# A mixer-and-experts kernel on one core: the first tile moved ahead of the set-up, the expert weights' preparation spread over 8 slots with the bias row inside the load, and five product buffers for three

## The chip, the cores and the metric

The kernel runs on 1 core of a Trainium2 chip. Its time is device time in microseconds (us) for one execution. The time before is the median of 3 runs; a profile of one execution comes with it. TensorE (PE) multiplies matrices and writes to PSUM, VectorE (DVE), ScalarE (ACT) and GpSimd (POOL) do elementwise work, and SyncE (SP) issues most DMAs.

## The reference

One layer of two parts on x of 8 sequences x 1024 tokens x 128 channels. Each part is added to its input, and what is added is normalized. The first part is a linear attention with a decay for each of 16 heads of 8 channels:

```python
xx = pad(x by one token)[:, :T] - x
r, k, v = (x + xx * maa_r) @ Wr.T, (x + xx * maa_k) @ Wk.T, (x + xx * maa_v) @ Wv.T
g = gelu((x + xx * maa_g) @ Wg.T, approximate=False)
w = exp(-exp(time_decay))                    # one decay for a head, u = time_faaaa
...
y = (r @ k) * Wmat @ v + r @ state * wb       # Wmat[i, j] = w ** (i - j - 1) below the diagonal, u on it
state = ws * state + k * wk @ v
out = groupnorm(y) * g @ Wo.T
```

The second part is a mixture of experts: a shared expert and 8 routed ones, of which each token takes its top 2:

```python
shared = new_gelu(xf @ Wfc_s + bfc_s) @ Wproj_s + bproj_s
gate = the top 2 of softmax(xf @ Wr), scaled to sum 1
routed = sum over e of (new_gelu(xf @ Wfc[e] + bfc[e]) @ Wproj[e] + bproj[e]) * gate[:, e]
```

with 128 -> 512 -> 128 channels in each expert.

## The kernel before

The 8192 tokens go in 16 tiles of 512. Work is laid out on a clock of slots: every engine has its own loop `for z in SLOTS` (365 slots), and a stage of tile t is written at slot 16 t + Z_STAGE, so a new tile enters every 16 slots while older ones are in later stages. A slot is an order and not a time: each engine works its list in order and waits on semaphores.

The stages of the first part, in slot order: statistics of x (`a_stats`, DVE), their reciprocal root (`a_rstd`, POOL), the negated mean (`nmr`, DVE), normalized x and its high half (`a_xn`, ACT), the low half (`a_xl`, DVE), the transposes to `xta` (`a_xT`, two DMA transposes on SP), the projections (`a_prj`, four quarters and then the gate `a_g`, PE), their copies to `rkv` (`a_ev`, ACT), the decayed keys and receptances `kend` and `rpow` (`a_kr`, POOL), and the matmuls of the state (`a_KV`, `a_rT`, `a_int`, PE; `a_kvm`, `a_state`, DVE). Then come eight head pairs p: a product `kv` = k x v (`a_kv`, POOL), a matmul with the decay matrix `toep` (`a_toep`, PE), and a product and two sums (`a_prod`, DVE). `y` is put together (`a_y`, DVE), squared (`g_sq`, ACT), its group norm is worked out by 13 small dependent operations (`g_chain`) and applied (`g_yn`, both DVE), and then y is transposed (`b_ynT`, PE), gated (`b_zz`) and multiplied by Wo (`b_o`). On PE, `b_ynT` of tile t stands ahead of `a_KV` of tile t+1.

The second part: x after the first part is normalized (`b_xst`, `b_xrs`, `b_xn2`, `b_xl`), transposed (`b_xT`, SP), routed (`b_lg`, PE; `route`, `place`, DVE), and its rows are scattered to DRAM by expert (`scatter`, eight indirect DMAs from POOL). Tiles form 5 groups of 2, 4, 5, 4 and 1. When a group is full, `blocks` (DVE) works out the table `tbl` of its 128-row blocks, and `a_toep` of the second head pair waits for it, since both use one PSUM bank. Expert work is 16 shared units (S) and 42 routed units (X) of 512 rows, written into the slots of a list; a unit takes four slots of hidden matmuls (`fc`), the gelu on ACT, four slots of output matmuls (`proj`), an eviction and a store. The first X unit is at slot 80. When a group's X units are stored, POOL gathers its tokens' two rows (`gather`, eight indirect DMAs for a tile), DVE combines them, ACT squares, POOL takes the root, DVE adds, and SP stores (`f_store`).

Each of the 9 experts' weights is loaded (`w_load`, three DMAs on SP: the 128 rows of Wfc, its last row broadcast, Wproj), the last row is subtracted (`w_sub`, POOL), then the bias row is loaded over row 127 (`w_bias`, SP), ACT makes the scaled high half (`w_fc_hi`, two operations) and centres Wproj (`w_proj`), and POOL makes the low half (`w_low`). One expert takes 6 slots from slot 4 on. Loads go into two buffers, so `w_load(i+2)` waits for `w_low(i)`.

Before the slots stands a set-up: parameters in, six transposes on PE, ACT copies them out, makes the decays with 16 exponentials (`toep`), and DVE centres V's weights, the bias rows and Wo, and makes the mixed weights `wm`.

## Time and profile before

| what | value |
|---|---|
| median of 3 runs | 955.59 us (949.15 to 959.75) |
| the profiled execution | 951.84 us, of which the span of the core is 950.1 us |
| PE busy | 760.9 us, 80% |
| DVE busy | 583.0 us, 61% |
| POOL busy | 530.2 us, 56% |
| ACT busy | 426.9 us, 45% |
| mean granted TensorE clock | 0.928 of full speed |

All times in the sections below are from the profiled execution, counted from the start of its span. The difference between 951.84 and 950.1 us lies around the span. Busy shares are averages over stages that differ: the views by stretch tell which engine is full where.

### The profile page before, as it was taken

Reading aid. Unit: us, or ns where it says so; the run is one execution under the profiler, and the core shown is the slowest. Engines: PE = TensorE matmul, PEld = TensorE weight load, DVE = VectorE, ACT = ScalarE, POOL = GpSimd, SP = SyncE. Lnnn points to the kernel's source line nnn. Section 1 sums busy time; section 2 is a strip of 40 time slices with the busy share of each in tenths; the row PEclk is TensorE's granted clock in tenths of the full one; section 3 lists DMA queues with packets and bytes.
Section 4 is the critical chain, followed back from the end, with each engine's and each line's share of the span. In section 5 each row is a group of like instructions: output and inputs, shape, how many; then the busy total and the mean of one; then the engine's idle time right before and its main releaser. Section 6 shows DMA issues by size and latency. Waiting matters only on the chain.

```text
span 950.1 us, 20547 instructions
## 1 busy us (share of the span) xinstructions
PE 760.9 (80%) x6068; PEld 598.0 (63%) x6068; DVE 583.0 (61%) x1769; ACT 426.9 (45%) x1053; POOL 530.2 (56%) x594
## 2 busy tenths in 40 slices
PE   1366766778989999898999899899998999988400
PEld 1244443566868767585878677687777888777400
DVE  3388886987778878487977768466874221021132
ACT  3645654444454445455454445445443533433111
POOL 4356564656366465757655455837572744452773
PEclk9898887989999999999999999999999999999765
DMA  6543634336153333615344133515233444354441
GB/s 194 163 133 112 167 130 169 108 102 197 57 159 123 115 104 100 182 46 139 100 125 129 62 94 83 138 34 123 79 102 87 118 112 107 82 134 118 107 113 41
DMA packets 171805, 108.98 MB, mean 115 GB/s; under 512 B 94243, under 2 KB 145579, under 8 KB 171702
## 3 DMA queue, kind: packets, MB, share of 16 engines
q1 hardware_dynamic: 163510, 90.86, 33.6%
q0 software_dynamic: 8192, 16.79, 6.2%
q8 instruction: 58, 0.95, 0.4%
q14 instruction: 45, 0.37, 0.2%
HBM read 24.22 MB, written 63.96 MB: 93 GB/s over the span
## 4 chain that ended last, share of the span: by engine, by line
PE 44%; SPq 16%; DVE 13%; issue 10%; POOL 6%; DMA 5%; ACT 4%; POOLq 0%; ACTq 0%; DVEq 0%
PE bank L1218 43%; SPq L426 9%; POOL yg L614 4%; DMA xTt<-xhl 2%; DVE prod L902 2%; DVE y L912 2%; SPq L440 2%; SPq L405 1%; DMA yg<-in_L_ffn_bfc 1%; SPq L396 1%; SPq L389 1%; DVE asg L1001 1%; DMA rows<-yw 1%; DVE gtm L937 1%; POOL frs L535 1%
## 5 line engine op out<-in xcount | busy, mean ns | idle before, releaser
L1218 PE MATMUL bank<-wexp,hid 128*128 (+1 forms) x1856 | 272.9, 291 | 0.0
L1218 PEld LDWEIGHTS bank<-wexp,hid 128*128 128x128 f32 x1856 | 228.5, 194 | 16.1
L735 ACT ACTIVATE hid<-bank 128x512 f32<-128x512 f32 x232 | 136.3, 595 | 176.1 <-PE bank L1218 163.9
L1218 PE MATMUL bank<-kv,toep 128*128 128x256 f32 x512 | 144.5, 408 | 22.8 <-DVE prod L902 10.3
L614 POOL DMA_INDIRECT yg<-rows,slots x128 | 125.3, 979 | 62.9 <-issue 37.2
L1218 PE MATMUL bank<-xX,wexp 128*128 128x128 f16 x2016 | 146.8, 221 | 14.1 <-ACT hid L735 12.3
L573 POOL TENSOR_TENSOR kv<-rkv 128x512 f32<-128x512 f32 x128 | 136.3, 1080 | 19.3 <-PE bank L1218 19.1
L597 POOL DMA_INDIRECT rows<-xhl,slots x128 | 125.9, 984 | 37.6 <-issue 36.4
L1218 PEld LDWEIGHTS bank<-xX,wexp 128*128 x2016 | 130.4, 99 | 24.1 <-issue 17.4
L1218 PEld LDWEIGHTS bank<-kv,toep 128*128 128x128 f32 x512 | 93.1, 200 | 40.5 <-issue 22.0
L902 DVE TENSOR_TENSOR prod<-bank,rkv 128x512 f32<-128x512 f32 x128 | 87.2, 681 | 20.3 <-PE bank L1218 18.2
L911 DVE TENSOR_REDUCE y<-prod 128x32 f32<-128x256 f32 x128 | 79.1, 618 | 5.4
L1093 DVE SCALAR_TENSOR_TENSOR acc<-yg,gk,acc 128x128 f32<-128x128 f32 x128 | 35.0, 347 | 70.4 <-DMA acc<-shared 45.9
L1218 PE MATMUL bank<-xTt,wexp 128*128 128x512 f16 x192 | 55.9, 402 | 27.3 <-DMA xTt<-xhl 16.9
L912 DVE TENSOR_REDUCE y<-prod 128x32 f32<-128x256 f32 x128 | 77.7, 607 | 0.0
L1218 PE MATMUL bank<-wa_lo,xta 128*128 128x384 f16 x128 | 43.7, 341 | 29.7 <-DMA xta<-xha 20.7
L741 ACT ACTIVATE yw<-bank 128x512 f32<-128x512 f32 x58 | 34.6, 597 | 70.2 <-PE bank L1218 55.5
L1218 PE MATMUL bank<-wa_hi,xta 128*128 128x384 f16 x256 | 65.6, 340 | 0.0
L1218 PE MATMUL bank<-wexp,onesr 64*128 (+1 forms) x232 | 52.8, 228 | 12.2 <-ACT yw L741 8.3
L1218 PEld LDWEIGHTS bank<-wexp,onesr 64*128 64x128 f16 x232 | 21.5, 93 | 62.4 <-issue 53.2
L533 POOL TENSOR_SCALAR ave<-amv 128x4 f32<-128x4 f32 x16 | 3.1, 192 | 94.4 <-DVE amv L861 94.1
L658 ACT ACTIVATE rkv<-bank 128x384 f32<-128x384 f32 x64 | 30.5, 488 | 54.1 <-PE bank L1218 52.4
(183 smaller groups left out, 1061.4 us busy)
## 6 DMA issues: line engine op xcount, KB each, us to landing
rows<-zeros SPq DMA_DIRECT2D x138, 256.0 KB, 2.6
rows<-yw SPq DMA_DIRECT2D x168, 64.0 KB
shared<-yw SPq DMA_DIRECT2D x64, 64.0 KB
acc<-shared SPq DMA_DIRECT2D x16, 256.0 KB, 3.1
out<-ob SPq DMA_DIRECT2D x16, 256.0 KB, 2.5
xres<-in_L_attn_x SPq DMA_DIRECT2D x7, 512.0 KB, 7.2
xX<-rows SPq DMA_TRANSPOSE x168
yg<-in_L_ffn_Wfc SPq DMA_DIRECT2D x8, 256.0 KB, 2.7
```

What stands on the lines that cost most here:

```text
L426: sp.dma_start_transpose(dst[:, b], rows_of[g][bass.ds(v, P), :].bitcast(F16))\
L573: pool.tensor_tensor(kv[n % 3][:, :].rearrange("p (f n m) -> p f n m", n=N, m=N), k.unsqueeze(3).to_broadcast([P, 2 * Q, N, N]), v.unsquee ...
L597: pool.indirect_dma_start(out=rows_of[g].bitcast(F16), out_offset=bass.IndirectOffsetOnAxis(ap=slots[:, 2 * Q * u + i:2 * Q * u + i + 1], ...
L614: pool.indirect_dma_start(out=yg[u % 2][:, P * i:P * (i + 1)], out_offset=None, in_=rows_of[g], in_offset=bass.IndirectOffsetOnAxis(ap=slo ...
L658: return act.activation(o, i, ACT.Copy, scale=scale)
L735: act.activation(hid[:, n % 2, j, :], bkF[j % 2][:, :], ACT.Gelu_apprx_tanh, scale=FC_DESCALE)\
L741: act.activation(yw[n % 2][:, :], bkP[:, :], ACT.Copy, scale=PROJ_DESCALE).then_inc(s["y_ev"], 1)
L902: dve.tensor_tensor(prod[n % 2][:, :].rearrange("p (f n m) -> p f n m", n=N, m=N), bkT[n % 2][:, :].rearrange("p (f n m) -> p f n m", n=N, ...
L911: dve.tensor_reduce(y4[:, 2 * p], p5[:, 0], AX.X, ALU.add)
L912: dve.tensor_reduce(y4[:, 2 * p + 1], p5[:, 1], AX.X, ALU.add).then_inc(s["a_red"], 1)
L1093: dve.scalar_tensor_tensor(out=a, in0=yg[u % 2][:, (Q * k + q) * P:(Q * k + q + 1) * P], scalar=gk[:, 2 * Q * u + Q * k + q:2 * Q * u + Q ...
L1218: return pe.matmul(o, lhsT, rhs, start=start, stop=stop, **k)
```

## The change

Set-up: ACT copies the transposed weights out first, V's first of all; `nmr(0)` and `a_rstd(0)` stand ahead of the slots; of the 16 exponentials four stand behind `a_xn(0)`, then comes the copy to `wa_hi`, then the other twelve; POOL masks `toep` in two halves. The centring of the bias rows and of Wo moves on DVE from ahead of the first tile to behind its `a_xl` and the diagonal of `toep`. PE's projections wait for `wa_low` alone and no longer for Wo, the router and the bias rows, which PE awaits at `a_toep` and `b_o`.

Input: only the first 1024 tokens are loaded at the start; the seven loads of 512 KB go from ahead of the slots to one in 32 slots.

Stages: statistics 7 slots earlier, rstd 5, `nmr`, `a_xn` 2, `a_xl`, `a_xT` 1; `a_kv` of pairs 0 to 4 up to 2 slots earlier; `b_xl` one slot later at the head of DVE's slot, so behind `a_y`; `blocks` from slot 47 to 49, so behind the first `a_prod` of the tile two further on; `scatter` 2 slots earlier. The units stay in the same slots; the gathers of tiles 6, 8, 9 and 10 move up by 7 to 12.

Weights: 8 slots for an expert, from slot 6 on; the last `w_low` is at slot 75 (before 54). The load takes rows 0 to 126 of Wfc and puts the bias row on row 127 itself, by a fourth DMA; `w_sub` works on 127 rows. `w_bias` and its wait are gone.

Product buffers: `kv` has 5 buffers for 3.

```diff
-Z_STATS, Z_RSTD, Z_NMR, Z_XN, Z_XL, Z_XT, Z_EDGE, Z_PRJ, Z_G = 0, 1, 2, 3, 4, 5, 7, 8, 12
+Z_STATS, Z_RSTD, Z_NMR, Z_XN, Z_XL, Z_XT, Z_EDGE, Z_PRJ, Z_G = -7, -4, 0, 1, 3, 4, 6, 8, 12
-Z_KR, Z_RT, Z_KVM, Z_ST, Z_INT, Z_KV, Z_TOEP, Z_RS, Z_Y = 13, 14, 15, 16, 17, 14, 15, 16, 24
+Z_KR, Z_RT, Z_KVM, Z_ST, Z_INT, Z_TOEP, Z_RS, Z_Y = 13, 14, 15, 16, 17, 15, 16, 24
+Z_KV = (14, 14, 15, 15, 16, 17, 18, 19)
-Z_XST, Z_XRS, Z_XN2, Z_XL2, Z_XT2, Z_LG, Z_ROUTE, Z_RANK, Z_PLACE = 36, 37, 38, 40, 41, 44, 45, 46, 47
-Z_SCAT = 54
-PREP0, PREP_STEP = 4, 6
+Z_XST, Z_XRS, Z_XN2, Z_XL2, Z_XT2, Z_LG, Z_ROUTE, Z_RANK, Z_PLACE = 36, 37, 38, 41, 41, 44, 45, 46, 47
+Z_BLOCKS, Z_SCAT = 49, 52
+PREP0, PREP_STEP = 6, 8
...
-        kv = [sb(f"kv{i}", [P, TOK]) for i in range(3)]
+        KB = 5
+        kv = [sb(f"kv{i}", [P, TOK]) for i in range(KB)]
...
             def w_load(i):
...
-                sp.dma_start(w_fc[i % 2], wfc[e] if e < E else wfc_s).then_inc(s[f"w_in{i % 2}"], 16)
+                sp.dma_start(w_fc[i % 2][0:P - 1, :], src[0:P - 1, :]).then_inc(s[f"w_in{i % 2}"], 16)
...
+                sp.dma_start(w_fc[i % 2][P - 1:P, :], bfc[e:e + 1, :] if e < E else bfc_s.rearrange("(a c) -> a c", a=1))\
+                  .then_inc(s[f"w_in{i % 2}"], 16)
...
-            def w_bias(i):
-                e = E if i == 0 else i - 1
-                sp.wait_ge(s["w_sub"], i + 1)
...
-            w_load(0)
-            w_load(1)
-            for b in range(1, B):
-                sp.dma_start(xd[:, b, :, :], xv[:, b, :, :]).then_inc(s[f"x_in{b + 1}"], 16)
             for z in SLOTS:
+                for b in range(1, B):
+                    if z == 32 * b - 20:
+                        sp.dma_start(xd[:, b, :, :], xv[:, b, :, :]).then_inc(s[f"x_in{b + 1}"], 16)
...
-                for i in range(EXP):
-                    if z == PREP0 + PREP_STEP * i + 1:
-                        w_bias(i)
-                    if z == PREP0 + PREP_STEP * i + 5 and i + 2 < EXP:
+                if z == Z_XT:
+                    w_load(1)
+                for i in range(EXP - 2):
+                    if z == PREP0 + PREP_STEP * i + 7:
                         w_load(i + 2)
...
-                past(pool, "a_toep", n - 2)
+                past(pool, "a_toep", n - KB + 1)
...
-                    if z == PREP0 + PREP_STEP * i + 2:
+                    if z == PREP0 + PREP_STEP * i + 5:
                         w_low(i)
...
-                act.wait_ge(s[f"w_row{i % 2}"], 16 * (i // 2 + 1))
+                act.wait_ge(s["w_sub"], i + 1)
...
+            for i in (V_, R_, K_, G_):
+                act.wait_ge(s["setup_t"], 5)
+                copy(wst[:, i, :], (bkA, bkB, bkC, bkT0)[i][:, 0:C]).then_inc(s["setup_ev"], 1)
...
-            for h in range(H):
-                act.activation(toep[:, h, :], ebar, ACT.Exp, scale=lwb[:, h:h + 1]).then_inc(s["toep_e"], 1)
...
                 if z == Z_XN:
+                    decays(range(HP // 2))
                     act.wait_ge(s["wmix"], 2)
                     copy(wa_hi[:, :, :, :], wm, W_SCALE).then_inc(s["wa_ev"], 1)
+                    decays(range(HP // 2, H))
...
                     if z == PREP0 + PREP_STEP * i + 1:
+                        w_proj(i)
+                    if z == PREP0 + PREP_STEP * i + 3:
                         w_fc_hi(i)
...
                     place(u)
-                    if u in LAST:
-                        blocks(LAST.index(u))
+                u = tile_at(z, Z_BLOCKS)
+                if u in LAST:
+                    blocks(LAST.index(u))
...
-            pe.wait_ge(s["set_a"], 4)
-            pe.wait_ge(s["setup_ev"], 6)
             for z in SLOTS:
...
                 if z == Z_PRJ:
-                    pe.wait_ge(s["late_lo"], 4)
+                    pe.wait_ge(s["setup_ev"], 5)
+                    pe.wait_ge(s["wa_low"], 1)
```

## Rows read from the trace of the kernel before

**Rows 1.** The page's 40 slices of the span, busy tenths of PE and DVE

```profile
PE   1366766778989999898999899899998999988400
...
DVE  3388886987778878487977768466874221021132
```

**Rows 2.** Busy time by stretch: tile starts on PE, steady state, tail; columns as headed

```profile
core 0: us, PE busy (x) PEld busy (x) DVE busy (x) ACT busy (x) POOL busy (x), PEclk, DMA share, GB/s
31.40:64.20 32.80, 19.67 (x79) 12.74 (x80) 19.43 (x46) 18.32 (x58) 20.11 (x18) 0.87 0.36 113
...
140.30:182.10 41.80, 30.57 (x160) 21.49 (x161) 32.59 (x98) 15.85 (x42) 21.67 (x25) 0.79 0.32 110
182.10:225.00 42.90, 34.60 (x250) 26.39 (x248) 38.30 (x103) 20.31 (x45) 25.04 (x28) 0.92 0.50 163
...
400.00:500.00 100.00, 93.20 (x778) 73.73 (x777) 82.98 (x258) 52.60 (x124) 62.70 (x70) 1.00 0.37 104
...
900.00:950.10 50.10, 4.77 (x35) 4.02 (x35) 13.32 (x48) 5.59 (x33) 28.91 (x33) 0.59 0.31 85
```

**Rows 3.** Timeline of the first 32 us: start, us, engine line op, idle before

```profile
11.72 4.76 ACT L785 ACTIVATE toep<-hid,lwb 128x128 f32<-128x128 f32 x16
...
21.02 1.34 DVE L1130 TENSOR_REDUCE hid<-xX 64x9 f32<-64x1152 f32 x1
...
24.45 1.65 ACT L664 ACTIVATE xn<-xres,anm,ars 128x128 f32<-128x128 f32 x4 [7.00 <-DVE anm L865]
...
26.66 1.04 ACT L658 ACTIVATE wa_hi<-hid 128x1024 f16<-128x1024 f32 x1
...
27.50 2.62 SPq L405 DMA_TRANSPOSE xta<-xha  x2
...
31.47 0.48 PE L1218 MATMUL bank<-wa_lo,xta 128*128 128x384 f16 x1 [20.65 <-DMA xta<-xha]
```

**Rows 4.** Who waited for whom between 30 and 225 us: total, times, longest

```profile
POOL wexp L548 <- ACT yg L658: 49.6, 8, 13.2
ACT wexp L658 <- DMA yg<-in_L_ffn_bfc: 29.8, 8, 7.8
```

**Rows 5.** Timeline of ACT and POOL around the weights, tiles 0, 1 and 3

```profile
42.00 0.63 ACT L658 ACTIVATE wexp<-yg 128x512 f16<-128x512 f32 x1 [3.18 <-DMA yg<-in_L_ffn_bfc]
...
44.47 1.05 POOL L559 TENSOR_TENSOR kend<-rkv,wend 128x512 f32<-128x512 f32 x1
...
68.40 0.63 ACT L658 ACTIVATE wexp<-yg 128x512 f16<-128x512 f32 x1 [7.75 <-DMA yg<-in_L_ffn_bfc]
...
69.60 0.85 ACT L658 ACTIVATE rkv<-bank 128x384 f32<-128x384 f32 x2
...
74.50 1.05 POOL L559 TENSOR_TENSOR kend<-rkv,wend 128x512 f32<-128x512 f32 x1 [2.35 <-ACT rkv L658]
...
136.62 0.63 ACT L658 ACTIVATE wexp<-yg 128x512 f16<-128x512 f32 x1 [7.13 <-DMA yg<-in_L_ffn_bfc]
```

**Rows 6.** Timeline of small DVE operations of `g_chain` beside POOL's run of products

```profile
74.52 1.10 DVE L937 TENSOR_TENSOR gtm<-gsq,gve 128x64 f32<-128x64 f32 x1
...
148.78 5.86 DVE L937 TENSOR_TENSOR gtm<-gsq,gve 128x64 f32<-128x64 f32 x1
...
190.91 5.63 DVE L934 SCALAR_TENSOR_TENSOR gsq<-grs 128x64 f32<-128x64 f32 x1
```

**Rows 7.** Groups by line: POOL's products, DVE's statistics, low halves

```profile
L573 POOL TENSOR_TENSOR kv<-rkv 128x512 f32<-128x512 f32 x128 | 136.3, 1080 | 19.3 <-PE bank L1218 19.1
...
L856 DVE BATCH_NORM_STATS2 ast<-xres 128x6 f32<-128x128 f32 x64 | 13.8, 276 | 0.0
...
L861 DVE BATCH_NORM_AGGREGATE amv<-ast 128x2 f32<-128x6 f32 x64 | 5.7, 149 | 0.0
```

**Rows 8.** DMA view of 60 to 80 us: GB/s of all 16 engines in 40 slices

```profile
GB/s 0 0 0 185 78 43 209 10 94 225 344 165 101 140 253 359 419 406 356 266 37 0 0 33 0 0 0 0 0 66 184 393 250 95 162 284 396 411 397 373
```

**Rows 9.** Timeline around the table of the second group, at tile 7

```profile
325.37 2.04 PE L1218 MATMUL bank<-kv,toep 128*128 128x256 f32 x4 [2.06 <-DVE tbl L1080]
```

**Rows 10.** Timeline of the tail: POOL's first gather of the fourth group, its last

```profile
877.40 0.95 POOL L614 DMA_INDIRECT yg<-rows,slots  x1 [15.96 <-DMA rows<-yw]
...
934.17 0.97 POOL L614 DMA_INDIRECT yg<-rows,slots  x1 [0.30 <-issue]
```

More of the change, by code:

```diff
@@ L646, in _ @@
                     gather(u, part)
-                if z == 1:
-                    pool.wait_ge(s["toep_e"], H)
-                    pool.affine_select(out=toep[:, :, :], in_=toep[:, :, :], compare_op=ALU.is_ge, fill=0.0,
-                                       base=-1, pattern=[[0, H], [1, P]], channel_multiplier=-1)\
+                if z in (2, 3):
+                    half = slice((z - 2) * HP, (z - 1) * HP)
+                    pool.wait_ge(s["toep_e"], half.stop)
+                    pool.affine_select(out=toep[:, half, :], in_=toep[:, half, :], compare_op=ALU.is_ge, fill=0.0,
+                                       base=-1, pattern=[[0, HP], [1, P]], channel_multiplier=-1)\
                         .then_inc(s["toep_m"], 1)
+                if z == 5:
+                    pool.wait_ge(s["rest_in"], 16 * 2)
+                    pool.tensor_tensor(wrt[:, :], wrt[:, :], wrtb[:, :], ALU.subtract).then_inc(s["r_sub"], 1)
         @block.scalar
@@ L783, in _, with decays @@
             act.activation(wend[:, :], lwb[:, 0:H], ACT.Exp, scale=pidx[:, 1:2]).then_inc(s["set_a"], 1)
[L784 to L794 removed]
+            def decays(heads_of):
+                for h in heads_of:
+                    act.activation(toep[:, h, :], ebar, ACT.Exp, scale=lwb[:, h:h + 1]).then_inc(s["toep_e"], 1)
             b_view = wexp[0:64, :].rearrange("p (e f) -> p e f", f=E_STEP)[:, :, BIAS:BIAS + C]
@@ L1120, in _ @@
             dve.wait_ge(s["set_d"], 4)
+            nmr(anm, amv, ars, "a_rs", "a_nmr", 0)
             dve.wait_ge(s["setup_ev"], 5)
@@ L1148, in _ @@
                 t = tile_at(z, Z_NMR)
-                if t is not None:
+                if t:
                     nmr(anm, amv, ars, "a_rs", "a_nmr", t)
@@ L1160, in _ @@
                                              op0=ALU.mult, op1=ALU.subtract).then_inc(s["late_lo"], 1)
-                    dve.wait_ge(s["toep_m"], 1)
-                    for h in range(H):
-                        dve.scalar_tensor_tensor(out=toep[:, h, :], in0=ident[:, :], scalar=lwb[:, H + h:H + h + 1],
-                                                 in1=toep[:, h, :], op0=ALU.mult, op1=ALU.add)\
-                           .then_inc(s["toep_d"], 1)
                 u = tile_at(z, Z_X1)
@@ L1174, in _ @@
                     nmr(xnm, xmv, xrs, "b_xrs", "b_nmr", u)
-                u = tile_at(z, Z_XL2)
-                if u is not None:
-                    b_xl(u)
                 u = tile_at(z, Z_ROUTE)
```

109 lines of the change are left out of this document (59 added, 50 removed).

## The prediction, made before the change was run

> **What bounds the kernel now.** Start with the 40 slices [rows 1]: PE is at 9 tenths from about the tenth slice to the 37th, below that at both ends. So there are three stages, and each has its own limit. The view by stretch [rows 2] gives them sizes. From 31.4 us, where PE starts the projections of tile 0, the next tiles start at 64.2, 99.5, 140.3, 182.1 and 225.0 (five stretches, of which three are shown); no routed unit is there yet, PE is busy for 20 to 35 us of each 33 to 43, and DVE for 33 and 38 us of the last two. I call this the ramp: chains through several engines bound it, with DVE near full at its end. From 225 us on PE is busy for 93 us of 100 [rows 2]: PE bounds, and what another engine saves there is worth nothing by itself. The tail: POOL waits 15.96 us for the fourth group's last stored rows, gathers from 877.4 us without a pause, five tiles of eight gathers, and the last begins at 934.17 [rows 10]; in the last 50 us PE is busy for 4.77 us [rows 2]. So the end is the moment when PE has finished group four, plus some 73 us that the change leaves alone (the same slots for tiles 11 to 15). Whatever brings PE sooner into its full stage moves the end by as much.
>
> Last, the waits of the ramp [rows 4]: ACT waited 29.8 us in 8 times for the bias row, POOL 49.6 us for ACT behind it. They tell where the ramp's chains are held.
>
> **The first tile.** Before: ACT makes 16 exponentials from 11.72 to 16.5 us and only then copies the weights out; DVE centres the bias rows (21.02, 1.34 us, and as much again) and others; `xn` starts at 24.45 after 7.00 us idle, the transposes are issued at 27.50, and PE starts at 31.47 [rows 3]. After: parameters are in at 7.7 us as before, and PE's transposes, four copies, DVE's centring and the root on POOL (about 1.2 us) put `nmr(0)` near 11; `xn` starts when ACT is through its small copies, 12. Then 1.65 for `xn`, 0.65 and 0.7 for the halves, 2.6 for the transposes and 1.4 to landing (27.50 + 2.62 to 31.47, [rows 3]): 19 us. ACT has meanwhile four exponentials at 0.30 (4.76 / 16), `wa_hi` 1.04, twelve exponentials 3.6, and then expert 0's `w_proj`, 2.7 us, which stands ahead of the first copy of `rkv`: from 14.2 that makes 23. The copies (0.49 each) with `w_fc_hi` (1.3) between end near 27, so `kend(0)` starts at 27.5 where it was at 44.47 [rows 5]: minus 17. If all these overlap well it is 25, if ACT's set-up holds the copies 31: minus 14 to minus 19. `toep` is no new end: its second half is masked by 21 us and DVE's sixteen diagonal operations end by 24, ahead of the first `a_toep` near 31, and the bias rows and Wo fit behind them before the first `kvm`.
>
> **The bias row.** It is loaded behind `w_sub` and, on SP, behind three loads of 256 KB; ACT waited 3.18, 7.75 and 7.13 us for it [rows 5], and behind that wait stood the copies of `rkv` (69.60, though their matmuls were done near 66.5) and, in tiles 2 and 3, the copies, the square and the edge that PE waits for. The first wait is in the 17 us. Of the other 26.6 us most overlap with DVE's products, which are the longer chain. I take minus 8 (minus 3 to minus 14).
>
> **Statistics earlier.** Four at 0.276 and four at 0.149 are 1.1 us net of overlap [rows 7] that stand now between `kvm` and the state's sums on DVE, and will stand where DVE waits for the square. In four ramp tiles: minus 4 (0 to minus 5). In the full stage PE hides it: 0.
>
> **Scatter earlier, contention.** In tiles 3 and 4 the eight scatters held POOL until 149.4 and 191.3 us, some 2.6 us past the last copy of `rkv`, and one DVE operation of normally 0.23 us took 5.86 and 5.63 us, through the whole run of `kend`, `rpow` and three `kv` [rows 6]. With the scatter two slots up, `g_chain` may be through sooner: minus 5 (0 to minus 11).
>
> **Five buffers.** They remove PE's waits for `kv` (3.6 us in the ramp) but lengthen POOL's run at the head of a tile from five to seven operations, by 2 x 1.08 us [rows 7], exactly beside `g_chain`, whose result PE awaits ahead of `a_KV`. In tile 1 each operation of `g_chain` beside the run took about 1.0 us for 0.23 [rows 6]. With the copies no longer late, `kend` starts some 3 us behind y instead of 6.5, so more of the chain falls beside the run. I take plus 6 over tiles 1 to 4 (0 to plus 15).
>
> The Trainium skill ("SBUF — State Buffer", Who interferes with whom) says that a DVE operation with two SBUF inputs and a GpSimd operation that reads SBUF exclude each other for a whole instruction. The 1.10 us agree with that; the 5.86 us do not follow from one instruction of 1.08 us, they are five in a row.
>
> **The weights.** Nine preparations cost what they did (ACT 4 us, POOL 2.4 us each), but three of them now fall in tiles 3 and 4, where DVE is fullest: plus 3 (0 to plus 6). The last is at slot 75, the first X unit at 80, behind several us of PE work: 0.
>
> **The load of 127 rows.** No row shows such a shape. The near bound is the load of 128 rows, which lands in about 2.7 us; the far one is that it goes no faster than one of the 16 DMA engines: 419 GB/s in the best slice [rows 8] is 26 GB/s each, 254 KB take 9.9 us, and what SP issues next ends behind it on that engine. The w_sub of each load is nine slots away, so this alone is hidden; `b_xT` of tiles 0 and 1 stands four slots (some 9 us) behind a load, and PE waits for it. Taken between the ends: plus 2 (0 to plus 7).
>
> **The full stage.** `blocks` goes behind one `a_prod` (1.9 us) and the state's sums, and PE's second `a_toep` waits for it: 2.06 us of wait before [rows 9] become about 4.9. This happens at tiles 3, 7 and 12; at 3 DVE is the bound and it costs nothing. Plus 5.6 (2 to 7). `b_xl` behind `a_y` starts 0.6 us later in front of a wait of PE: five times, plus 2 (0 to 3). The seven input loads in SP's list and the gathers of tiles 8 to 10 twelve slots earlier lie beside PE work: 0 (0 to plus 4).
>
> **The sum.** -17 -8 -4 -5 +6 +3 +2 +5.6 +2 = -15.4 us on the profiled execution: 951.84 - 15.4 = 936. The median of the runs lies 3.8 us above the profiled one, a quarter of the forecast's gain.
>
> **The rivals.** (A) The ramp gives all: ends taken the good way for the first five terms (-19 -12 -5 -8 +2) and half the cost behind, +8: 951.8 - 34 = 918 to 926. For it speaks that ACT's waits are long and many; against it that DVE is at 38 of 43 us in the last ramp tile. (B) The 127-row load is slow as above: beside `b_xT` also the first tile's transposes land behind it (2.5 us), and weights are late for ACT once or twice: plus 9 in place of plus 2: 943. The Trainium skill ("DMA: Bandwidth & Descriptors", Why a DMA increments its semaphore by 16 and not by 1) says that a hardware-queue DMA runs on the largest number of engines up to 16 that divides the slowest dimension, and gives one engine for 127 partitions; by that rule the far bound holds. (C) The ramp is bounded by DVE and POOL after the first tile, so the later terms vanish and tiles 1 to 4 give back part of the 17 us: about 949. (D) Slower: POOL's longer run starves `g_chain`, in every tile. The two starved operations lasted as long as five POOL operations; seven make 7.9 us, and if in the full stage only the extra 2.2 us reach PE in 11 tiles (24 us) and in the ramp 5 us in four (20 us): 936 + 44 - 11 = 969. It decides from about 2 us a tile on. Against it: in the full stage the chain ends before `kend` starts, and medians of its operations are 0.23 us. That the change doesn't do what it says is no rival of size: all moves are in the lists.
>
> **How the numbers follow.** Forecast 0.47 (its own range 928 to 944), A 0.22, B 0.15, C 0.08, D 0.06, others 0.02. The range, 914 to 950, holds all but D, the low end of A and a part of C. A measurement of this kernel tells about 1% from no change. Faster by over 1%: nearly all of the forecast and A, a third of B, 0.74. Within 1%: the rest of B, C, a little of the forecast, 0.19. Slower: D and others, 0.07.
>
> **What would show it.** PE's first projection at 18 to 22 us and `kend(0)` at 25 to 31 (the first term). No wait of ACT on a bias row. PE's start of tile 5 near 202 us (225 - 23). Where `g_chain` lies beside POOL's run, DVE operations of 1 us or more in tiles 1 to 4. The full stage as long as before plus 4 to 10 us, with PE waiting for `tbl` 4 to 5 us twice. Tail unchanged. The prediction fails if the ramp's tiles take as long as before (then C), or if PE's waits per tile grow in the full stage (then D).

## The result, and the profile of the changed kernel

The change makes the kernel **slower**: 1006.31 us (median of 4 runs, 1003.24 to 1009.24) against 956.39 us (4 runs), a ratio of 1.053 with a 95% interval of 1.046 to 1.060. The forecast was 936 us. The profiled execution took 1003.24 us, of which the span is 1001.4.

The page of the changed kernel, busy tenths in 40 slices and the granted clock, to be laid beside [rows 1]:

```profile
PE   2755846399999759897989696999898696999530
...
PEclk9897978699999879999999797999899897999855
```

Before, PE stood at 8 or 9 tenths from the tenth slice to the 37th. Now it is at 3 in the eighth (175 to 200 us), at 5 in the 15th, and at 6 in the 23rd, 25th, 32nd and 34th: PE stops for up to 11.3 us at a time in the middle of what was its full stage. Whom it waits for, over the whole span (engine and tile, releaser: us in total, times, longest), first before and then after:

```profile
PE bank L1218 <- DMA xTt<-xhl: 16.9, 7, 3.5
...
PE bank L1218 <- DVE tbl L1080: 7.7, 3, 2.9
```

```profile
PE bank L1226 <- DMA xTt<-xhl: 57.3, 9, 11.3
...
PE bank L1226 <- DVE tbl L1085: 19.3, 3, 7.3
```

So the wait for `xTt`, the transpose of the FFN input that SP issues in `b_xT`, has grown by 40 us, and the wait for the table by 12. The time of each tile says where they fall. The table has the start of `gT` on ACT, once a tile, in us; the kernels in the last three columns come below.

```
tile   before    changed (minus before)   xT first    both mends   best
1       75.61     59.55  (-16.1)            60.69       60.60       59.96
2      111.73    103.07  ( -8.7)           104.04       97.15       93.89
3      148.34    147.35  ( -1.0)           148.71      135.46      135.90
4      191.84    204.69  (+12.9)           193.16      183.02      177.55
5      238.54    242.47  ( +3.9)           231.79      221.47      215.77
7      313.62    317.64  ( +4.0)           307.88      297.53      290.89
8      356.01    375.76  (+19.8)           353.81      343.65      334.65
9      400.31    416.28  (+16.0)           394.76      384.61      381.63
12     526.35    553.44  (+27.1)           530.52      520.49      509.81
13     571.58    614.62  (+43.0)           580.81      570.78      555.78
15     667.16    705.52  (+38.4)           671.48      661.44      646.63
span   950.1    1001.4   (+51.3)           958.3       946.8       925.1
```

Three things are to be seen. Tiles 0 and 1 are 14 and 16 us early, about as forecast. Tiles 2 and 3 give that back, 7.4 and 7.7 us. And the tiles 4, 8 and 13 come 13.8, 15.7 and 16.0 us later against before than the tile ahead of each, and the tail adds 12.9; the other tiles of the full stage lose less (10 to 12 together 11.1 us). The three follow the last tiles of the groups (1, 5 and 10) by three, and when they are projected, SP issues `b_xT` of the tiles 2, 6 and 11; behind tile 14, the last of the fourth group, the same place lies in the tail.

The queue of SP around tile 6's `xTt`, by which tile 8 is held, before and after (start, us it took to issue, SPq line, operation):

```profile
346.64 1.24 SPq L413 DMA_TRANSPOSE xTt<-xhl  x1
...
354.27 10.79 SPq L426 DMA_TRANSPOSE xX<-rows  x8
```

```profile
358.00 10.78 SPq L424 DMA_TRANSPOSE xX<-rows  x8
368.89 1.24 SPq L411 DMA_TRANSPOSE xTt<-xhl  x1
```

And PE after, with its busy time by stretch (columns: stretch, us, PE busy, granted clock, DMA share, GB/s):

```profile
371.81 1.44 PE L1226 MATMUL bank<-xTt,wexp 128*128 128x512 f16 x3 [9.96 <-DMA xTt<-xhl]
```

```profile
338.00:354.00 16.00, 14.38 (x119) 1.00 0.48 125
354.00:370.00 16.00, 7.85 (x54) 0.85 0.17 42
370.00:386.00 16.00, 12.98 (x94) 0.83 0.54 164
```

The eight loads of the group's first two routed units now stand in front of the transpose. They wait for the group's last scatters (POOL, up to 356), take 10.8 us to issue, and only then SP comes to `xTt`, for which PE has been waiting. PE's pause costs a little more behind itself: the granted clock was 1.00 (2.4 GHz) from 338 to 354 us and 0.83 in the 16 us from 370 on, a mean of stretches at that level and at the lower one of 1.2 GHz.

The second loss is in SP's queue too, at every load of weights in tiles 0 to 4. Before (first fence, 256 KB as 128 rows) and after (254 KB as 127 rows), each with what is issued behind it:

```profile
84.76 0.34 SPq L372 DMA_DIRECT2D yg<-in_L_ffn_Wfc  x1
85.14 0.44 SPq L374 DMA_DIRECT2D acc<-in_L_ffn_Wfc  x1
```

```profile
80.78 0.38 SPq L367 DMA_DIRECT2D yg<-in_L_ffn_Wfc  x1
81.21 4.60 SPq L368 DMA_DIRECT2D acc<-in_L_ffn_Wfc  x1
...
90.55 3.44 SPq L411 DMA_TRANSPOSE xTt<-xhl  x1
```

SP stands still for 4.7 us in the median behind each such load (3.7 to 7.9 in eight), and PE could begin on the transpose issued at 90.55 only 8.9 us later, where the median from issue to landing is 2.8. ACT also waited 9.3 us, once, for a Wproj that stands in the queue behind such a load.

### The profile page after: what moved, and what is told of

The parts are those of the page before. It is cut to its first block, busy times and chain, and to the rows that moved or that the text cites. A ratio compares the mean times of both kernels' runs of the same rounds, so it can differ in the third digit from the quotient of the medians.

```text
span 1001.4 us, 20549 instructions
## 1 busy us (share of the span) xinstructions
PE 773.1 (77%) x6068; PEld 604.7 (60%) x6068; DVE 613.6 (61%) x1769; ACT 424.7 (42%) x1053; POOL 538.0 (54%) x595
## 4 chain that ended last, share of the span: by engine, by line
PE 44%; DVE 16%; issue 13%; SPq 12%; POOL 7%; DMA 6%; ACT 2%; POOLq 0%; DVEq 0%; ACTq 0%
PE bank L1226 43%; SPq L424 6%; DMA xTt<-xhl 4%; POOL yg L610 4%; POOL rows L593 2%; DVE prod L907 2%; DVE y L917 2%; SPq L438 1%; DVE asg L1006 1%; DVE gk L1022 1%; SPq L368 1%; DVE state L897 1%; DMA yg<-rows,slots 1%; DVE xha L876 1%; DVE y L916 1%
## 5 line engine op out<-in xcount | busy, mean ns | idle before, releaser
L1226 PE MATMUL bank<-wexp,hid 128*128 (+1 forms) x1856 | 278.0, 294 | 0.0
L1226 PEld LDWEIGHTS bank<-wexp,hid 128*128 128x128 f32 x1856 | 233.1, 197 | 16.4
L569 POOL TENSOR_TENSOR kv<-rkv 128x512 f32<-128x512 f32 x128 | 138.6, 1106 | 76.3 <-PE bank L1226 76.2
L1226 PE MATMUL bank<-kv,toep 128*128 128x256 f32 x512 | 147.0, 416 | 37.9 <-DVE tbl L1085 19.3
L593 POOL DMA_INDIRECT rows<-xhl,slots x128 | 129.9, 1015 | 35.2 <-issue 35.2
L1226 PEld LDWEIGHTS bank<-kv,toep 128*128 128x128 f32 x512 | 95.7, 205 | 56.1 <-issue 40.5
L1226 PE MATMUL bank<-xTt,wexp 128*128 128x512 f16 x192 | 58.6, 419 | 69.4 <-DMA xTt<-xhl 57.3
L1226 PEld LDWEIGHTS bank<-xTt,wexp 128*128 128x128 f16 x192 | 16.8, 103 | 84.2 <-issue 53.7
L989 DVE MAX8 top<-bank 128x8 f32<-128x8 f32 x64 | 6.3, 160 | 91.1 <-PE bank L1226 87.4
```

What stands on the lines that cost most here:

```text
L569: pool.tensor_tensor(kv[n % KB][:, :].rearrange("p (f n m) -> p f n m", n=N, m=N), k.unsqueeze(3).to_broadcast([P, 2 * Q, N, N]), v.unsque ...
L593: pool.indirect_dma_start(out=rows_of[g].bitcast(F16), out_offset=bass.IndirectOffsetOnAxis(ap=slots[:, 2 * Q * u + i:2 * Q * u + i + 1], ...
L1226: return pe.matmul(o, lhsT, rhs, start=start, stop=stop, **k)
```

## The experiments

Unless said otherwise, times are medians, and the ratio is to the kernel before in runs on the same chip (952.7, 951.9, 952.4, 953.7 and 953.8 us in the five sets).

**1. The transpose ahead of the loads.** In SP's list, within a slot:

```
+                if tile_at(z, Z_XT2) is not None: b_xT(u)
                 for k in LOAD_AT.get(z, ()):
                     x_load(k)
                 for n in STORE_AT.get(z, ()):
                     y_store(n)
-                if tile_at(z, Z_XT2) is not None: b_xT(u)
```

> Base is the changed kernel (1006). One edit: in a slot of SP's list, the FFN transpose b_xT comes ahead of the loads of the routed units (x_load), nothing else. Theory Q (queue order): moving the scatters two slots up also moved the first x_loads of each group to the very slot of b_xT, and ahead of it in SP's list; they wait for the group's last scatters, and PE waits for the transpose behind them. In the trace the tiles 4, 8 and 13 came 13.8, 15.7 and 16.0 us later against the kernel before, of which the next tile gave back 8.9, 3.8 and 3.7, and the end another 13. Expected by Q: 42 us less, 964 (955 to 975), and PE's waits for xTt from tile 4 on fall from 10 us each to 3 or less. Rival P (the longer run of products on POOL delays scatters and state): under 10 us less, 997 or more. Rival L (the load of 127 rows on one DMA engine is what delays the transposes): 1000 or more, since the transposes still stand behind the loads.

Measured: 961.91 us, ratio 1.011 (1.009 to 1.013): 44.4 us less, by moving three lines. PE's wait for `xTt` is 11.7 us in 2, both in the ramp. The queue theory holds, to 2 us.

**2. The load of 127 rows in two.**

```
-    sp.dma_start(w_fc[i % 2][0:P - 1, :], src[0:P - 1, :])
+    for a, b in ((0, 112), (112, P - 1)):
+        sp.dma_start(w_fc[i % 2][a:b, :], src[a:b, :])
```

> Base is the changed kernel (1006). One edit: each load of 127 rows of Wfc is two DMAs, of 112 and of 15 rows. Theory L: the load of 127 rows goes over one DMA engine, holds what SP issues behind it by 4 us and makes the transposes of tiles 0 to 2 land 9 us after their issue; tiles 2 and 3 came 7.4 and 7.7 us later than before. Expected by L: SP's next issue back to about 0.4 us, landing of xTt near 3 us, 12 to 15 us less, 991 to 994. If L alone made the whole loss it would be 956. Rival (the ramp's tiles are late for another reason, the products on POOL or the bias operations on DVE): no more than 4 us less, 1002 or more.

Measured: 998.08 us, ratio 1.048 (1.047 to 1.050), 8.2 us less. SP's issue behind the load, first with one DMA and then with two (ns min/median/max of eight):

```profile
L368 SPq DMA_DIRECT2D acc<-in_L_ffn_Wfc x8: 3662/4708/7904, 20.8 to 141.9; - x8
```

```profile
L369 SPq DMA_DIRECT2D acc<-in_L_ffn_Wfc x8: 359/380/436, 18.6 to 134.9; - x8
```

The same 254 KB no longer hold the queue: it was the shape, not the bytes. Tiles 2 and 3 come 6 and 11 us earlier than in the changed kernel. Of the 11 us, 8.1 are left at tile 4, where the stall of experiment 1 is still in place.

**3. Both.**

> Base is the changed kernel (1006). Both edits: b_xT ahead of x_load in the slot, and the load of 127 rows as 112 and 15. Q and L together: 42 + 14 us less, 950 (940 to 960). If the two losses cover for each other (a tile that is late from one waits less for the other): 960 to 970. If neither holds: 1000 or more.

Measured: 950.60 us, ratio 0.9985 (0.9955 to 1.0015): the two add up, the load being worth 11.3 us once the stall is gone. With that the kernel is level with the one before, where the forecast had 15 us of gain.

**4. Three product buffers** (`KB = 3`, `Z_KV` 14 to 21, one a slot), in the changed kernel as it is.

> Base is the changed kernel (1006). One edit: three product buffers instead of five, with the products at the slots of the kernel before. Q and L: the time stays within 6 us, 1000 to 1012. Rival P (the longer run on POOL, and POOL's waits for PE with all products behind it, 76.2 us in the trace of the changed kernel against 19.1, make the loss): 20 us or more less, 986 or below.

Measured: 995.52 us, ratio 1.044 (1.041 to 1.048), 10.8 us less. Between the theories: a third loss, of middle size.

**5. The same with both mends.**

> Base is the kernel with both mends (b_xT first, load of 112 and 15 rows), 950.6, 947 in its profile. One edit: three product buffers at the slots of before. With the stalls in place three buffers gave 11 us. In that trace tiles 10, 11 and 12 took 42.4, 44.8 and 41.9 us against 44.9, 48.7 and 43.5 with five, 8 us together; in tiles 4, 5 and 8 three buffers took 2.5 more. Theory K (five products ahead on POOL delay kend, rpow and the roots of the next tiles): 6 to 10 us less, 941 to 945. Rival (the 11 us were a different length of the stalls): within 3 us, 948 to 953.

Measured: 935.41 us, ratio 0.983 (0.978 to 0.988): 15.2 us less than experiment 3, more than either theory had.

**6. `blocks` back in slot 47**, on experiment 3.

> Base is the kernel with both mends, 950.6. One edit: blocks in slot 47 behind place, as before, not in slot 49. PE waited for tbl 19.2 us in 3 against 7.7 in the kernel before. Theory T: each microsecond of that wait is on the path, 9 to 12 us less, 939 to 942. Rival: what blocks then delays on DVE (a_kvm, a_state, two products) makes PE wait as much elsewhere, within 3 us of 950.6; the prediction's number was 5.6 us, 945.

Measured: 945.01 us, ratio 0.992 (0.989 to 0.996): 5.6 us less. PE's waits for `tbl` fell from 19.2 us to 9.8; of the 9.4 us somewhat more than half reached the end.

**7. Three buffers and `blocks` in slot 47.**

> Base is the kernel with both mends, 950.6. Both edits of the two kernels above (three product buffers, blocks in slot 47). If the two add: 931 to 936, some 2% below the kernel before. If they cover for each other, or one does nothing: 940 to 945.

Measured: 929.67 us, ratio 0.975 (0.969 to 0.980): the two add, 20.9 us.

**8. Scatters back in slot 54**, on experiment 3.

> Base is the kernel with both mends, 950.6. One edit: the scatters back in slot 54 (and with them the loads of routed units in slot 59 and the fills). The prediction gave the earlier scatter -5 us (0 to -11), from starved operations in tiles 3 and 4. If that holds: 955 to 961 with the scatters late. If the earlier scatters are worth nothing once the queue is mended: 948 to 953. If they cost even so (POOL has eight scatters ahead of the next tile's ars): 945 or less.

Measured: 943.19 us, ratio 0.989 (0.985 to 0.994), 7.4 us less. But the profiled spans differ by 1.4 us only (945.4 and 946.8): tile 15's `gT` is 5.8 us later than in experiment 3 and the tail 7.2 us shorter. Runs of this kernel spread by 6 us; experiment 11 has the same edit on another base. The edit moves more than the scatters: the planner also takes from this constant the slots of the first routed loads, of the zero fills, and the limit from which gathers count as the tail's (`ZTAIL`), so the gathers of tiles 6, 8, 9 and 10 go back by 7 to 12 slots too.

**9. Five buffers, products in the old slots**, on experiment 3.

```
-Z_KV = (14, 14, 15, 15, 16, 17, 18, 19)
+Z_KV = (14, 15, 16, 17, 18, 19, 20, 21)     # KB stays 5
```

> Base is the kernel with both mends, 950.6. One edit: still five product buffers, but the products at the slots of before (one a slot, to slot 21). Tells whether the 15 us that three buffers gave come from the number of buffers or from the order. Theory R (what costs is the length of POOL's unbroken run kend, rpow, kv..., in which DVE operations with two inputs in SBUF stand still: an operation group ob took 8.79 us beside eight POOL operations and 6.74 beside six): the products still run on as soon as POOL comes to them, so within 5 us of 950.6. Rival (the order of kv against ors, xrs and scatters is what costs): 936 to 942.

Measured: 935.68 us, ratio 0.984 (0.981 to 0.988). My expectation fell and the rival's range was met: the number of buffers costs and brings nothing, all of the 15 us are in the slots. What I had missed: in the old slots `ors` stands in POOL's list behind the fourth product, in the new ones behind the sixth. The profiles of experiments 3, 9 and 5 at tile 10 show the run on POOL and one single operation of DVE beside it (group of four, of which three take 0.35 us):

```profile
433.69 1.07 POOL L556 TENSOR_TENSOR kend<-rkv,wend 128x512 f32<-128x512 f32 x1
434.70 1.06 POOL L556 TENSOR_TENSOR rpow<-rkv,wpow 128x512 f32<-128x512 f32 x1
435.70 6.26 POOL L570 TENSOR_TENSOR kv<-rkv 128x512 f32<-128x512 f32 x6
...
432.23 8.79 DVE L1107 SCALAR_TENSOR_TENSOR ob<-acc,frs,xres 128x128 f32<-128x128 f32 x4
```

```profile
429.44 4.13 POOL L570 TENSOR_TENSOR kv<-rkv 128x512 f32<-128x512 f32 x4
...
425.96 7.77 DVE L1107 SCALAR_TENSOR_TENSOR ob<-acc,frs,xres 128x128 f32<-128x128 f32 x4
```

```profile
427.66 3.11 POOL L570 TENSOR_TENSOR kv<-rkv 128x512 f32<-128x512 f32 x3
...
424.18 6.74 DVE L1107 SCALAR_TENSOR_TENSOR ob<-acc,frs,xres 128x128 f32<-128x128 f32 x4
```

One operation stood for 8.0, 7.0 and 6.0 us beside six, four and three products (and `kend` and `rpow` each time). This is what [rows 6] showed in tiles 3 and 4 before. From tile 10's `gT` to tile 11's it took 47.4, 45.5 and 44.8 us in the three. Over the whole span PE's waits for DVE's `prod` are 12.3 us in experiment 3 and 5.9 in 9, those for `asg` 9.1 and 5.5. How much of the 15 us comes through held operations of DVE, and how much because POOL itself comes to `ors` later, no run tells apart.

**10. The kernel before with the scatters in slot 52**, and nothing else of the change.

```
-Z_SCAT = 54
+Z_SCAT = 52
```

> Base is the kernel BEFORE the change, 952. One edit: scatters in slot 52 in place of 54, and with them, by the planner, the first loads of each group's routed units in slot 57, the slot of b_xT and ahead of it. Theory Q, now alone: the stall of 10 us and more at tiles 4, 8, 13 and behind tile 15, as far as the order is the cause by itself: 30 to 45 us slower, 982 to 997. Rival (the stall needs the other parts of the change as well): under 15 us slower, 967 or less.

Measured: 993.64 us, ratio 1.046 (1.041 to 1.050). One constant brings 41 us of the 50, in the kernel before, with tiles 4, 8 and 13 at 58.4, 55.2 and 57.0 us instead of 43.5, 42.4 and 45.2. The stall needs no other part of the change. Since the constant also moves the scatters, fills and gathers, this run doesn't single out the queue; experiment 1, which changes the order alone, does.

**11. The best version.** Experiment 7 with the scatters in slot 54.

> Base is the kernel with both mends, three buffers and blocks in slot 47: 929.7. One edit: scatters in slot 54. With five buffers the same edit gave 7 us by the medians (943.2 for 950.6) and 1.4 by the profiled spans: the full stage 6 us longer to tile 15, the tail 7 shorter. If the medians are right: 922 to 925. If the spans are right: 927 to 932. If the earlier scatters only help the full stage once the buffers are three: 933 to 937.

Measured: 923.07 us (4 runs, 920.54 to 927.08), ratio 0.970 (0.966 to 0.973), the fastest of all but for experiment 14, which equals it. It is 3% below the kernel before, and the earlier slot costs 6.6 us by the medians even with the queue in order (the single runs of the two kernels overlap: 925.55 to 930.92 in experiment 7).

**12. What holds a DVE operation.** Three kernels run a test behind their end, with all other work done: DVE makes operations of the form of `ob` beside runs of POOL. In the first, POOL's operations are plain products; DVE makes four, beside 0, 1, 2, 3, 5 and 7.

> Base is the 929.7 kernel. Behind its end, with all else at rest, DVE does the four operations of ob (two inputs in SBUF, 128x128 f32) six times beside 0, 1, 2, 3, 5 and 7 operations of POOL (128x512 f32, two inputs in SBUF) in a row, and then four operations with one input six times beside the same. The time is 40 to 80 us longer for it, and isn't compared. Theory R: the first two-input operation lasts as long as POOL's whole run, k times 1.05 us, the other three 0.25 us each; with one input nothing is held. Rival (they only share by turns): each two-input operation lasts about one POOL operation, so four take 4 us beside five or seven of POOL.

Measured (one run each of these three, 984.25, 1005.32 and 1017.36 us with the test in it, not compared). Beside 0, 3 and 5 operations:

```profile
922.39 1.14 DVE L1238 SCALAR_TENSOR_TENSOR ob<-acc,frs,xres 128x128 f32<-128x128 f32 x4 [0.33 <-POOL one L662]
...
929.36 4.13 DVE L1238 SCALAR_TENSOR_TENSOR ob<-acc,frs,xres 128x128 f32<-128x128 f32 x4 [0.20 <-POOL one L662]
933.69 5.14 DVE L1238 SCALAR_TENSOR_TENSOR ob<-acc,frs,xres 128x128 f32<-128x128 f32 x4 [0.20 <-POOL one L662]
```

They take turns: each DVE operation waits for one of POOL, 1.0 us, and beside 7 the four still take 5.13. The same with one input tensor (0.88 us alone, 4.93 beside five). My theory R fell for this case. The second test puts a gather ahead of the run, and uses the form of `kv`.

> Base is the 923 kernel. Behind its end, with all else at rest, DVE does the four operations of ob (two inputs in SBUF) beside: one gather issued by POOL and then 0, 3, 5, 7 plain products of POOL in a row; 3, 5, 7 products in the form of kv without a gather; a gather and then 3, 5, 7 in the form of kv; and last a gather and 5 of kv beside four operations with one input, and beside four sums. Time not compared. In the kernel one ob operation took 8.0, 6.98 and 5.95 us beside a gather and then 8, 6 and 5 operations of POOL, while in the first test, without a gather and with plain products, each operation waited for one of POOL only. Theory G (an operation that starts under a gather is held through the whole run behind it): first operation k times 1.05 + 1 us after a gather in both forms, by turns without one. Rival F (the form of kv does it, with or without a gather). Rival N (neither: by turns everywhere, 1 us each; then what holds it in the kernel stays open).

Measured: nothing about a gather with a run behind it. DVE's four operations (1.14 us, unhindered) began 0.5 us ahead of the gather and were over when the run began. Without a gather the form of `kv` took turns as well (4.36 us for four beside five). The expectation's words for the next one, that nothing met, are right for the run, not for the gather. The third lets DVE work for 3.2 us, so that it is at work when the run begins.

> Base is the 923 kernel. Behind its end, with all else at rest, DVE does twelve operations of the form of ob (0.28 us each alone, so they reach over 3.4 us), beside: nothing; one gather of POOL; two gathers; one gather and then 3, 5, 7 products in the form of kv without a pause; two gathers and then 3, 5, 7; two gathers and 5 plain products; and last two gathers and 5 of kv beside twelve operations with one input, and beside twelve sums. In the test before, DVE had done its four operations before the gather began, so nothing met. Time not compared. Theory G (an operation that starts under a gather is held by the gather and the whole run behind it): one of the twelve takes 1 us + k times 1.05. Rival T (by turns): none over 2.5 us; behind the gather each operation waits for one product, 1.05 us. Sums, with one input, aren't held in either.

Measured, twelve operations beside one gather and 5 and 7 products, and then twelve sums with the first of the 5 products that follow two gathers:

```profile
934.95 6.80 DVE L1256 SCALAR_TENSOR_TENSOR ob<-acc,frs,xres 128x128 f32<-128x128 f32 x4 [0.20 <-POOL one L667]
...
944.05 8.85 DVE L1256 SCALAR_TENSOR_TENSOR ob<-acc,frs,xres 128x128 f32<-128x128 f32 x4 [0.20 <-POOL one L667]
...
999.51 2.41 DVE L1264 TENSOR_REDUCE gve<-acc 128x1 f32<-128x128 f32 x12 [0.20 <-POOL one L667]
...
1002.09 1.07 POOL L677 TENSOR_TENSOR rkv<-rkv 128x512 f32<-128x512 f32 x1
```

A single operation lasted 3.7, 6.0 and 8.1 us with 3, 5 and 7 products behind one gather, and 3.7, 5.7 and 7.8 behind two: the run, at 1.02 us each, and the rest of the gather. Theory G's number holds: one operation of DVE is held through the whole run. Two gathers with no product behind them held nothing (twelve operations in 3.2 us), so it is the run that holds. An operation with one input tensor (TENSOR_SCALAR) was held for 5.8 us beside five. The twelve sums (TENSOR_REDUCE) tell nothing of the run: they ended at 1001.92, before it began at 1002.09. Beside plain runs sums are not slowed: of the 256 `y<-prod` of experiment 11's kernel 102 lie beside a product of POOL, and none lasts over 0.63 us.

The test doesn't tell whether the gather is needed ahead of the run, or only that DVE is at work when it begins. The traces of the two kernels and of the fifteen without a test do. They have 522 runs of three or more TENSOR_TENSOR of POOL without a pause. In 66 the first follows a gather or scatter within 0.06 us. In 55 of these one operation of DVE lasted over 2.2 us, and 53 of the 55 ended within 0.2 us of the run's end; in the other 11 DVE came to no operation with two inputs from SBUF before the last 1.6 us of the run. In the remaining 456 runs no operation lasted so long, though in 179 of them DVE was at work when the run began. Nor must DVE be at work when the run begins: in 20 of the 55 it was not. In experiment 3, tile 9, POOL went from a gather into its run of seven at 383.72, and DVE's `dl` (128x4, 0.15 us at 430.89) came 2.2 us into it and was held to its end:

```profile
385.90 5.03 DVE L996 TENSOR_TENSOR dl<-top 128x4 f32<-128x4 f32 x1
```

So what holds an operation of DVE in these kernels is a run directly behind an indirect DMA. Why, no run tells.

**13. `ob` out of the run's way**, on experiment 3: slot 28 of its step in place of 30.

> Base is the kernel with both mends, 950.6 (five buffers, products in the new slots). One edit: the last step of each early output tile, ob, at slot 28 of its step instead of 30, so that in DVE's list it stands ahead of route and not in front of POOL's run kend, rpow, kv. Theory R (DVE's operations held beside the longer run are what the new slots of the products cost; ob lost 8.4 us in two places, asg and oh by turns another 12): 4 to 8 us less, 943 to 947. Rival (ob's hold is off the path, or what follows in the list, the route, is held in its place): within 3 us of 950.6.

Measured: 951.62 us, ratio 0.999 (0.996 to 1.003): no gain. The groups of DVE say why, first experiment 3, then this one:

```profile
L1107 DVE SCALAR_TENSOR_TENSOR ob<-acc,frs,xres 128x128 f32<-128x128 f32 x64 | 27.6, 492 | 48.1 <-POOL frs L531 48.1
...
L1023 DVE TENSOR_SCALAR gk<-th 128x4 f32<-128x4 f32 x16 | 3.4, 213 | 0.0
```

```profile
L1107 DVE SCALAR_TENSOR_TENSOR ob<-acc,frs,xres 128x128 f32<-128x128 f32 x64 | 18.3, 347 | 50.4 <-POOL frs L531 50.4
...
L1023 DVE TENSOR_SCALAR gk<-th 128x4 f32<-128x4 f32 x16 | 10.9, 682 | 2.1 <-ACT th L719 2.1
```

`ob` lost its 9.3 us of hold and `gk`, further on in the list, took 7.5 of it on. Another victim doesn't help; a shorter run did in experiments 9 and 5, where the order on POOL changed with it.

**14. The 16 exponentials first**, on experiment 11: `decays(range(H))` ahead of the first `xn`, as in the kernel before.

> Base is the 923 kernel. One edit: ACT makes all 16 exponentials of the decays ahead of the first xn, as in the kernel before, 4.8 us ahead of it, instead of between xn and the copies. Theory (the first tile is the head of the chain, what it loses comes out at the end one for one): 3 to 5 us slower, 926 to 928, tile 0's copies 3 to 5 us later. Rival (tiles 1 to 4 are bound by DVE and take it up): within 1.5 us.

Measured: 922.64 us, ratio 0.969 (0.965 to 0.973): no loss. Tile 0's `gT` is 5.2 us later (32.32 against 27.08), tile 1's already 0.8 earlier. A microsecond of the first tile isn't a microsecond of the end.

**15. The statistics and the front of each tile in their old slots**, on experiment 11.

> Base is the 923 kernel. One edit: statistics, root, xn, its halves, the transposes and the edge of tiles 1 to 15 at the slots of before (0 to 7 instead of -7 to 6; tile 0 as it is but one slot later). The prediction gave the earlier statistics -4 us (0 to -5), in the ramp alone. If that holds: 925 to 928. If they gave nothing: 921 to 924. If they gave more (POOL's wait for amv was 94 us before and 10.5 after, and the xta transposes come sooner): 930 to 940.

Measured: 927.30 us, ratio 0.973 (0.970 to 0.977): 4.2 us slower by the medians. The single runs overlap (925.60 to 929.42 against 920.54 to 927.08), and in the profiles tile 5 comes 5.0 us later and tile 15 0.8 us earlier. The effect in the ramp is seen; that it reaches the end is not clear.

**16. The load in one DMA again**, on experiment 11.

> Base is the 923 kernel. One edit: the load of Wfc as one DMA of 127 rows again. With the stall of the queue mended the split gave 11.3 us (961.9 to 950.6), with it in place 8.2. If the loads' price is their own: 932 to 935. If it was partly shared with the products' order or the scatters: 927 to 931. The prediction had +2 (0 to +7).

Measured: 937.12 us, ratio 0.983 (0.979 to 0.986): 14.0 us slower. The load's price grows with what else is in order: 8.2, 11.3 and 14.0 us.

## Why the prediction was wrong, by its steps

The experiments 1, 3, 5, 7 and 11 lead in five steps from the changed kernel to one without the losses that were found: 1006.3, 961.9, 950.6, 935.4, 929.7 and 923.1 us. So the account is:

| term of the sum | forecast | measured | by |
|---|---|---|---|
| routed loads ahead of `b_xT` on SP | not in it | +44.4 | 1, 10 |
| load of 127 rows | +2 (0 to +7) | +8.2 to +14.0 | 2, 3, 16 |
| five buffers and their slots | +6 (0 to +15) | +15.2, all of it the slots | 5, 9 |
| scatter earlier, contention | -5 (0 to -11) | +6.6 to +7.4, with the gathers that move along | 8, 11 |
| `blocks` | +5.6 (2 to 7) | +5.6 to +5.7 | 6, 7 |
| statistics earlier | -4 (0 to -5) | -4.2, unclear | 15 |
| first tile, bias row, weights, `b_xl` | -17 -8 +3 +2 = -20 | -25, together | the rest |

The last line is the 29.3 us by which the best version beats the kernel before, less the 4.2 of the statistics. It keeps all that the change adds on this side.

**The step that failed** is "Scatter earlier, contention". It follows the scatter on POOL and looks for whom it holds there. But the slot of the scatter is also where the planner takes the slot of the first routed loads from (`16 * LAST[g] + Z_SCAT + 5`), and this went from 59 to 57, the slot of the next tile's `b_xT`, on another queue, in which loads are listed first. "The full stage" then counts what SP's list gets (seven input loads) without these. Put in the right order, the two made the kernel 44.4 us faster (experiment 1), and PE's ten-microsecond waits were gone. Nothing in the trace was misread; a constant was followed to two of its readers, the scatters and the gathers, and not to the loads. The range could not hold it, since no term and no rival had it. Rival D, the only slower one, has the right sign by another way.

**The load of 127 rows.** Rival B had the mechanism. The far bound of 9.9 us on one engine, from the best slice of [rows 8], is close to the 8.9 us after which the transpose landed, and SP's queue behind it stood 3.7 to 7.9 us at each load. By the rule that the Trainium skill gives ("DMA: Bandwidth & Descriptors", Why a DMA increments its semaphore by 16 and not by 1), 112 rows go over 16 engines and 15 over 15. The runs agree in that the hold vanished (median 4.7 us to 0.38), though no view here counts engines. The late weights of rival B came true as well: ACT's one wait of 9.3 us for Wproj is gone in experiment 3. What I did wrong was to take a value near the good bound for a thing that happens nine times in the set-up and the ramp, and to look only at `b_xT` behind it.

**Five buffers.** The measured 15.2 us lie at the far bound of the range. Mechanism right as far as DVE is starved, place and size wrong. The run of POOL starves DVE, as D said, but in the route (`asg`: 17.6 us in experiment 3 against 9.9 in 5; `oh` 15.1 against 10.9) and `ob` more than in `g_chain`. I read "five" as the change and the slots as its form; it is the other way round.

**Scatter earlier**, with the queue in order, is a loss by the medians. But the experiments 8 and 11 move the gathers too, and the traces tell the two apart. Up to tile 15's `gT` the earlier scatters gain 5.8 us (3 against 8) and 3.9 (7 against 11), near the forecast of 5. That is luck: at tile 5 the kernels differ by less than 0.6 us, so in the ramp, where I had put it, there is no gain. It comes between tiles 8 and 9, where PE waits 3.1 and 4.8 us for `xTt` with slot 54 and not at all with 52. The tail then loses 7.2 and 7.4 us. With 52, tile 6's gathers stand at slot 290, ahead of tile 15's scatters at 292; with 54 at 297, behind them. In experiment 3:

```profile
763.82 0.96 POOL L611 DMA_INDIRECT yg<-rows,slots  x1 [18.14 <-DMA rows<-yw]
...
788.02 0.31 ACT L750 ACTIVATE ob<-acc 128x128 f32<-128x128 f32 x1 [15.72 <-DVE acc L1099]
...
790.46 1.46 PE L1227 MATMUL bank<-xX,wexp 128*128 128x128 f16 x12 [14.85 <-ACT hid L737]
```

POOL stands for 18 us in front of the first gather, whose rows are not stored yet, and tile 15's scatters behind it end at 781.5 us (763.6 in experiment 8). ACT waits for that tile's sum in front of a gelu, and PE for the gelu. From 640 us on PE waits for `hid` for 24.0 and 24.3 us in experiments 3 and 7, for 13.3 and 12.6 in 8 and 11. The prediction had these gathers "beside PE work: 0 (0 to plus 4)", and the tail unchanged. No run moves the gathers alone, so their price is read from traces and not shown by an edit.

**What held.** The rows of the changed kernel that answer to [rows 3] and [rows 5]:

```profile
17.19 3.11 SPq L403 DMA_TRANSPOSE xta<-xha  x2
...
22.96 0.48 PE L1226 MATMUL bank<-wa_lo,xta 128*128 128x384 f16 x1 [12.08 <-DMA xta<-xha]
...
31.24 1.05 POOL L555 TENSOR_TENSOR kend<-rkv,wend 128x512 f32<-128x512 f32 x1
```

PE's first projection came at 22.96 us (forecast 18 to 22) and `kend(0)` at 31.24 (25 to 31), both just past the late end: ACT had the high half ready at 14.1, but SP stood behind the first load until 17.19. With the load in two (experiment 2) PE began at 18.83, where the prediction had 19. In the best version, which has other changes too, tile 5's `gT` is 22.8 us early, where I had written 23; in the changed kernel it is 3.9 us late. No wait of ACT on a bias row is left. PE waits for `tbl` for 7.0, 5.0 and 7.3 us at tiles 3, 7 and 12, where the prediction had 4.9 at each. Ahead of `blocks` stand not only the product, its two sums and the state's sums that it counted but also `kvm` and `zz`: at tile 12 this takes from 559.3 to 564.3 us. The price of 5.6 us came out since only part of the wait reached the end. The last line of the table, -25 for a forecast of -20, is a remainder: no experiment takes the first tile, the bias row, the weights and `b_xl` apart. Experiment 14 shows that the reason given for the first isn't quite right: I took 17 us as passed on one for one, and 5.2 of them can be taken away with no effect. The tail was to stay as it was and is 12.9 us longer. 9.1 of them went with the stall at tile 15 (PE waited 9.7 us for its `xTt`), since experiment 1's tail is 286.8 us against 295.9; 3.8 are left against the 283.0 of before, in which the gathers have moved.

## What to carry to other kernels

When a constant places a step, list every expression that reads it, and follow each one to its queue, ahead of what it lands there, before costing the step itself: one constant was 41 us here, and in the changed kernel three lines in another order gave 44 back. A transfer that waits for late data must not stand in an in-order queue ahead of one that the bound engine waits for; the same holds for a gather in POOL's list. Don't load 127 rows in one DMA: split them, here as 112 and 15. And keep a run of POOL operations directly behind a gather short, or put it elsewhere, since it can stop DVE for its whole length.

## What the runs showed of the hardware that was not expected

- DVE and POOL exclude each other in two ways. Beside plain runs they take turns, 1.0 us of wait for each DVE operation (4.13 us for four beside three, 1.14 alone). But when POOL goes from a gather or scatter straight into a run (within 0.06 us), the first DVE operation with two inputs in SBUF that meets the run is held to its end, 8.1 us beside seven. Of 66 such runs 55 held one for over 2.2 us, of 456 others none. The Trainium skill ("SBUF — State Buffer", Who interferes with whom) has the exclusion for a whole instruction, with which the turns agree; the hold over a whole run is longer than that, and here the measurement decides.
- An operation with one tensor input and a scalar from SBUF (TENSOR_SCALAR, 128x128 f32) takes turns and is held just as one with two inputs (4.93 us for four beside five, one of 5.8 us behind a gather). Sums (TENSOR_REDUCE) beside products are not slowed: none of 102 `y<-prod` over 0.63 us. Whether a run behind a gather holds a sum, no run shows.
- A DMA of 127 rows of 2 KB holds the queue that issued it: SP's next instructions took 3.7 to 7.9 us in place of 0.43. The same rows as 112 and 15 do not.
- Around a pause of PE of 10 us (361.8 to 371.8) the granted clock was 0.83 from 370 to 386 us, where it was 1.00 from 338 to 354.
